# Four-layer graph network on one core: sixteen visits a turn in counting, light tiles of the relational layer in groups of four, one opening block with all loads and the first norm

### What does this kernel compute?

```
h = relu(layernorm(x));  x = x + filter(h)       # THETA = (0.5, 0.3, 0.2, 0.1)
    deg = segment_sum(1, dst);  dis = clip(deg, 1) ** -0.5;  out = 0.5 * h
    three times:  h = h - segment_sum((h * dis)[src], dst) * dis;  out += THETA[k] * h
h = relu(layernorm(x));  x = x + gat(h)          # 8 heads, softmax over the edges of a target
h = relu(layernorm(x));  x = x + relational(h)   # 4 edge types, three rounds z1, z2, z3
    xw[t] = z @ W[t];  norm = deg^-0.5[row] * deg^-0.5[col] * edge_weight
    z = leaky_relu(segment_sum(xw[edge_type, col] * norm, row) + b);  result (x + z1 + z2 + z3) / 4
h = relu(layernorm(x));  x = x + attention(h)    # q[src] . k[dst], edge terms, softmax by target
```

### Which lines change?

1. Opening: `setup`, `clear_list`, `load_edges` and the filter's norm become one block, `opening`. SyncE issues all loads and then the stores of the pads, which GpSimd awaits only before its first send; ScalarE does scale, shift and relu of the norm in one instruction a window, where VectorE took two.
2. Counting: a turn of the loops on VectorE and TensorE holds two halves of eight visits; windows are rounded up to sixteen visits; the ring holds two groups of eight instead of four, and its place is a constant. The bank of a visit comes from a matmul of its own instead of from the key. The degree sums move from ahead of the counting to behind it, after the last store of counts.
3. Relational layer: of the 17 steps of sixteen light tiles, 16 are placed as 64 groups of four tiles, written out, nearly one after each dense step; the last step stands after dense step 77 of 84 in a loop. The 16 loops with bounds from registers are gone.

```diff
-SHARES = 16
+FIXED = 16
...
-def load_edges(k, io, edges, unsorted):
+def opening(k, io, h, pad, edges, unsorted):
 
 
     node, wgt, rows, rows1 = edges
+    EVEN, ODD, MEAN, DIFF = 1, 4, 0, 3
     with ExitStack() as ctx:
         beyond = k.sb(ctx, "next_dst", [P, 1], I32)
         nextf = k.sb(ctx, "next_dst_f", [P, 1])
         dst = k.sb(ctx, "flag_dst", [P, EC])
         back = k.sb(ctx, "flag_back", [P, EC])
         steps_back = k.sb(ctx, "steps_back", [P, 1])
-        s_z, s_dst, s_ld, s_cv, s_back, s_n = (k.sem("edge_pads_set"), k.sem("dst_loaded"), k.sem("edges_loaded"),
-                                               k.sem("flag_v"), k.sem("steps_back_counted"),
-                                               k.sem("steps_back_summed"))
+        stat = k.sb(ctx, "ln0_stat", [P, W, 6])
+        root = k.sb(ctx, "ln0_root", [P, 2, W])
+        s_z, s_dst, s_ld, s_cv, s_back, s_n, s_x, s_io, s_pad, s_v, s_var, s_std, s_ready, s_out, s_set, s_eps = (
+            k.sem(name) for name in ("edge_pads_set", "dst_loaded", "edges_loaded", "flag_v", "steps_back_counted",
+                                     "steps_back_summed", "x_loaded", "iotas_made", "pad_made", "ln0_v", "ln0_var",
+                                     "ln0_std", "ln0_ready", "ln0_normed", "constants_made", "eps_made"))
         pads = slice(E - (P - 1) * EC, EC)
         last = P - 1
+        full = N // P
+        of = lambda n: stat[:, :, n]
 
         def vector(v):
             v.memset(node[96:P, 1, pads], PAD_DST).then_inc(s_z, 1)
             v.memset(beyond[:, :], PAD_DST).then_inc(s_z, 1)
+            v.memset(k.x[:, full, :], 0.0).then_inc(s_z, 1)
             v.memset(node[96:P, 0, pads], NP).then_inc(s_z, 1)
             v.memset(node[96:P, 2, pads], 0).then_inc(s_z, 1)
             v.memset(wgt[96:P, pads], 0.0).then_inc(s_z, 1)
             v.memset(rows1[:, TE // P, :], 0.0).then_inc(s_z, 1)
             v.memset(rows[:, 0, TE // P, :], 0).then_inc(s_z, 1)
             v.memset(rows[:, 1, TE // P, :], PAD_DST).then_inc(s_z, 1)
+            v.memset(k.ones[:, :], 1.0).then_inc(s_set, 1)
+            v.memset(k.eps[:, :], EPS).then_inc(s_eps, 1)
+            v.wait_ge(s_io, 2)
+            v.tensor_scalar(k.ident[:, :], k.iota[:, :], k.pid[:, 0:1], None, ALU.is_equal).then_inc(s_set, 1)
+            v.tensor_scalar(k.before[:, :], k.iota[:, :], k.pid[:, 0:1], None, ALU.is_gt).then_inc(s_set, 1)
+            v.wait_ge(s_set, 3)
+            v.tensor_copy(k.ident16[:, :], k.ident[:, :]).then_inc(s_set, 1)
             step = Chain(v, s_cv)
             v.wait_ge(s_dst, 16 * (LOADS_BY_EDGE + 2))
             step(v.tensor_copy(dst[:, :], node[:, 1, :]))
@@ -488,12 +463,48 @@
             step(v.tensor_tensor(back[:, 0:EC - 1], dst[:, 0:EC - 1], dst[:, 1:EC], ALU.is_gt))
             step(v.tensor_tensor(back[:, EC - 1:EC], dst[:, EC - 1:EC], nextf[:, :], ALU.is_gt))
             v.tensor_reduce(steps_back[:, 0:1], back[:, :], AXX, ALU.add).then_inc(s_back, 1)
+            v.wait_ge(s_x, 32)
+            for w in range(W):
+                v.bn_stats(stat[:, w, :], k.x[:, w, :]).then_inc(s_v, 1)
             v.wait_ge(s_n, 1)
             step(v.tensor_copy(unsorted[:, :], k.ps[6][0:1, 0:1]))
+            step = Chain(v, s_v)
+            step.n = W
+            v.wait_ge(s_v, W)
+            step(v.tensor_tensor(of(MEAN), of(EVEN), of(ODD), ALU.add))
+            step(v.tensor_tensor(of(DIFF), of(EVEN), of(ODD), ALU.subtract))
+            step(v.tensor_tensor(of(EVEN + 1), of(EVEN + 1), of(ODD + 1), ALU.add))
+            step(v.scalar_tensor_tensor(of(DIFF), of(DIFF), D / 4.0, of(DIFF), ALU.mult, ALU.mult))
+            v.tensor_tensor(root[:, 0, :], of(EVEN + 1), of(DIFF), ALU.add).then_inc(s_var, 1)
+            step(v.tensor_scalar(of(MEAN), of(MEAN), -0.5, None, ALU.mult))
+            v.wait_ge(s_std, 1)
+            step(v.reciprocal(root[:, 0, :], root[:, 1, :]))
+            v.tensor_tensor(of(MEAN), of(MEAN), root[:, 0, :], ALU.mult).then_inc(s_ready, 1)
+            v.wait_ge(s_ready, 1)
+
+        def scalar(act):
+            act.wait_ge(s_eps, 1)
+            act.wait_ge(s_var, 1)
+            act.activation(root[:, 1, :], root[:, 0, :], ACT.Sqrt, bias=k.eps[:, 0:1], scale=1.0 / D).then_inc(s_std, 1)
+            act.wait_ge(s_ready, 1)
+            for w in range(W):
+                act.activation(h[:, w, :], k.x[:, w, :], ACT.Relu, bias=stat[:, w, MEAN:MEAN + 1],
+                               scale=root[:, 0, w:w + 1]).then_inc(s_out, 1)
+            act.wait_ge(s_out, W)
 
         def tensor(pe):
+            pe.wait_ge(s_set, 1)
             pe.wait_ge(s_back, 1)
             pe.matmul(k.ps[6][:, 0:1], k.ones[:, :], steps_back[:, 0:1], start=True, stop=True).then_inc(s_n, 1)
+
+        def gpsimd(pool):
+            pool.iota(k.iota[:, :], [[1, P]], base=0, channel_multiplier=0,
+                      allow_small_or_imprecise_dtypes=True).then_inc(s_io, 1)
+            pool.iota(k.pid[:, :], [[1, 1]], base=0, channel_multiplier=1,
+                      allow_small_or_imprecise_dtypes=True).then_inc(s_io, 1)
+            pool.memset(pad[:, :, :], 0.0).then_inc(s_pad, 1)
+            pool.wait_ge(s_pad, 1)
+            pool.memset(pad[:, :, 1:2], -1.0).then_inc(s_pad, 1)
 
         def sync(sp):
             sp.wait_ge(s_z, 2)
@@ -503,15 +514,22 @@
                              io["dst"][0:last * EC].rearrange("(p e) -> p e", e=EC)[1:last, 0:1]).then_inc(s_dst, 16)
                 sp.dma_start(beyond[last - 1:last, :],
                              io["dst"][last * EC:last * EC + 1].rearrange("(p e) -> p e", p=1)).then_inc(s_dst, 16)
-            sp.wait_ge(s_z, 8)
+            sp.wait_ge(s_z, 3)
+            sp.dma_start(k.x[:, 0:full, :], rows_in(io["x"][0:full * P, :])).then_inc(s_x, 16)
+            sp.dma_start(k.x[0:N - full * P, full, :], io["x"][full * P:N, :]).then_inc(s_x, 16)
+            sp.wait_ge(s_z, 9)
+            load_tiles(sp, rows[:, 1, :, :], io["dst"], s_ld)
+            load_tiles(sp, rows[:, 0, :, :], io["src"], s_ld)
             load_by_edge(sp, node[:, 0, :], io["src"], s_ld)
             load_by_edge(sp, node[:, 2, :], io["edge_type_4"], s_ld)
             load_by_edge(sp, wgt, io["edge_weight"], s_ld)
-            load_tiles(sp, rows[:, 1, :, :], io["dst"], s_ld)
-            load_tiles(sp, rows[:, 0, :, :], io["src"], s_ld)
             load_tiles(sp, rows1, io["edge_weight1"].rearrange("e a -> (e a)"), s_ld)
+            sp.wait_ge(s_pad, 2)
+            view = k.list_src[0:TT * P, :].rearrange("(c p e) r -> c p e r", c=CH, e=TT // CH)
+            for c in range(CH):
+                sp.dma_start(view[c], pad[:, :, :]).then_inc(k.s_list_pads, 16)
             sp.wait_ge(s_ld, 16 * (LOADS_BY_EDGE * 3 + LOADS_TILES * 3))
-        in_one_block(k, {"vector": vector, "tensor": tensor, "sync": sync})
+        in_one_block(k, {"vector": vector, "scalar": scalar, "tensor": tensor, "gpsimd": gpsimd, "sync": sync})
...
-VISITS = -(-(TE + BLOCKS + W * (BATCH - 1)) // P) * P
-AHEAD = 4
+HALVES = 2
+TURN = BATCH * HALVES
+VISITS = -(-(TE + BLOCKS + W * (TURN - 1)) // P) * P
 TO_KEY = 32
...
-        self.outs = [(what, c) for what in ("off", "block", "key", "src") for c in range(len(self.CHUNKS))]
+        self.outs = [(what, c) for what in ("off", "key", "src", "bank") for c in range(len(self.CHUNKS))]
...
         step(v.tensor_copy(self.table[:, :], self.packed[:, :]))
-        for i in range(2 * n, 4 * n):
-            ps, cols = self.number(i)
-            v.wait_ge(self.s_out, i + 1)
-            v.tensor_copy((self.key if i < 3 * n else self.low_src)[:, cols], ps).then_inc(self.s_taken, 1)
-        v.wait_ge(self.s_taken, 4 * n)
-        self.degrees(v, step)
         v.nop(nofuse=True).then_inc(self.s_z, 1)
 
-    def degrees(self, v, step):
-
+    def degrees(self, v):
+
+        step = Chain(v, self.s_dv)
+        self.stored(v)
         k, C7 = self.k, TILE_COLS // P
...
         pe.wait_ge(self.s_up, 1)
-        pe.wait_ge(self.s_taken, len(self.outs))
+        pe.wait_ge(self.s_row, (W + 1) * PER_WINDOW)
...
     def one_hots(self, v):
-        every = v.value_load(self.group_i[0:1, W:W + 1], min_val=1, max_val=VISITS // BATCH)
+        every = v.value_load(self.group_i[0:1, W:W + 1], min_val=1, max_val=VISITS // TURN)
         with v.Fori(0, every) as m:
-            v.wait_ge(self.s_used, m + 1)
-            v.nop(nofuse=True)
-            at = bass.ds(m % AHEAD, 1)
-            for n in range(BATCH):
-                v.tensor_scalar(self.hot_aj[:, at, n, :].rearrange("p a c -> p (a c)"),
-                                self.at_aj[:, :, :].rearrange("p a j -> p (a j)"),
-                                self.key[:, bass.ds(m * BATCH + n, 1)], None, ALU.is_equal)
-            v.tensor_tensor(self.hot_s[:, at, :, :].rearrange("p a n c -> p (a n) c"),
-                            bc(self.low_src[:, bass.ds(m * BATCH, BATCH)].unsqueeze(2), [P, BATCH, P]),
```

(132 more changed lines are left out.)

113 lines of the change are left out of this document (35 added, 78 removed).

### Where does the old version spend its time?

The page is one execution under the profiler, slowest core; times in us unless marked ns, Lnnn a source line. Parts: engine busy times, 40 slices in busy tenths (PEclk is TensorE's granted clock), DMA queues, the critical chain, the costliest instruction groups (busy, mean ns, idle before and its releaser), DMA issues. The chain is left out here.

```text
span 5792.1 us, 85813 instructions
## 1 busy us (share of the span) xinstructions
PE 4101.7 (71%) x17759; PEld 2666.2 (46%) x17760; DVE 3108.0 (54%) x7734; ACT 793.1 (14%) x2460; POOL 3367.6 (58%) x3325
## 2 busy tenths in 40 slices
PE   5977778799968788884765887987987544444431
PEld 5862222299934444442554444444454333333321
DVE  5977665599465665556677211211221555555555
ACT  1210011120012122222000100100100122222210
POOL 0047777788357777773300476476466277777751
PEclk9996665599978988896998898998998755555555
DMA  4320122377657777774544676766776533333331
GB/s 121 98 77 13 47 70 81 117 259 272 233 162 208 217 210 213 213 210 131 171 145 130 247 241 202 266 239 200 266 239 209 151 82 82 82 82 82 82 76 58
DMA packets 551062, 909.56 MB, mean 157 GB/s; under 512 B 100547, under 2 KB 388024, under 8 KB 511620
## 3 DMA queue, kind: packets, MB, share of 16 engines
q1 hardware_dynamic: 445086, 741.64, 39.5%
q0 software_dynamic: 105824, 165.90, 12.5%
HBM read 680.58 MB, written 226.65 MB: 157 GB/s over the span
## 5 line engine op out<-in xcount | busy, mean ns | idle before, releaser
L2825 POOL DMA_INDIRECT l_gathered<-l_table,l_st x816 | 773.7, 948 | 859.4 <-issue 782.1
L440 POOL DMA_INDIRECT by_src<-src_rec,src_pos x784 | 935.2, 1193 | 527.7 <-DVEq L353 289.0
L2016 POOL DMA_INDIRECT l_edges_by_src<-l_by_src,l_edges_st x816 | 789.2, 967 | 359.7 <-issue 221.9
L2016 POOL DMA_INDIRECT l_edges_by_src<-l_q,l_edges_st x816 | 771.7, 946 | 347.4 <-issue 244.4
L2095 PE MATMUL psum<-l_rows,l_edges_hot_t 128*128 x1632 | 443.6, 453 | 558.3 <-DVE l_scores L2964 533.1
L2894 PE MATMUL psum<-l_blocks,l_rows 128*128 128x512 f32 (+1 forms) x2016 | 817.9, 566 | 2.3 <-ACT l_rows L2836 2.3
L1914 PE MATMUL psum<-pair_hot_weight,pair_hot_dst 128*128 128x512 f32 x1200 | 652.1, 686 | 161.8 <-DVE pair_hot_dst L1904 156.8
L2853 DVE TENSOR_SCALAR l_hot<-iota,l_loc,l_weight 128x128 f32<-128x128 f32 x816 | 222.3, 357 | 922.1 <-PE psum L2910 872.2
L2095 PEld LDWEIGHTS psum<-l_rows,l_edges_hot_t 128*128 128x128 f32 x1632 | 379.5, 330 | 626.6 <-issue 626.6
L2894 PEld LDWEIGHTS psum<-l_blocks,l_rows 128*128 128x128 f32 x2016 | 374.3, 199 | 419.7 <-issue 414.9
L1138 PE MATMUL psum<-hot_block,hot_low_src 128*128 x1080 | 403.7, 485 | 149.3 <-issue 143.1
(11 more groups left out here) (502 smaller groups left out, 5078.9 us busy)
## 6 DMA issues: line engine op xcount, KB each, us to landing
l_blocks<-pair_blocks SPq DMA_DIRECT2D x216, 1024.0 KB
l_counts<-counts SPq DMA_DIRECT2D x67, 1600.0 KB
pair_blocks<-pair_block SPq DMA_DIRECT2D x75, 1024.0 KB
l_edges_loc<-loc_by_tile SPq DMA_DIRECT2D x416, 128.0 KB, 3.0
l_rows<-l_edges_by_src SPq DMA_DIRECT2D x204, 256.0 KB
l_sum_rows<-l_rows SPq DMA_DIRECT2D x204, 256.0 KB, 2.6
counts<-count_rows SPq DMA_DIRECT2D x25, 1600.0 KB
attr_space<-in_edge_attr SPq DMA_DIRECT2D x14, 1568.0 KB
```

Of the source, the lines that this page charges most:

```text
L440: pool.indirect_dma_start(table, bass.IndirectOffsetOnAxis(ap=pos[:, e:e + 1], axis=0), rec[:, e, :], None).then_inc(s_out[g % R], 16)
L2016: pool.indirect_dma_start(a[:, r, g, :], None, table_src, bass.IndirectOffsetOnAxis(ap=st[:, r, g:g + 1], axis=0))\
L2825: pool.indirect_dma_start(sent[:, p, g, :], None, by_type, bass.IndirectOffsetOnAxis(ap=st[:, p, g:g + 1], axis=0))\
```

### How fast was the old version?

| | |
|---|---|
| median of 3 runs | 5793.46 us (5789.57 to 5799.27) |
| the profiled execution: time, span | 5793.98 us, 5792.1 us |
| busy: TensorE, weight loads, VectorE, ScalarE, GpSimd | 71%, 46%, 54%, 14%, 58% |
| mean granted TensorE clock | 0.785 |
| end of the three opening blocks | 47.1 us |
| places of the edges ready, first send by GpSimd; last send | 348.2 us; 1521.2 us |
| degree sums (TensorE and VectorE), then first visit | 410.3 us to about 455 us; 460.5 us |
| last visit; last copy of counts; first counts loaded again | 1133.8 us; 1138 us; issued 1144.4 us |
| first and last matmul of the filter | 1151.7 us; 1582.4 us |
| relational layer: first projection; first and last light tile | 3205.4 us; 3254.1 us, 4486.7 us |
| light tiles and visits | 272 light tiles a round, 1080 visits (135 groups) |

### What happened to the run time?

Faster: a run takes 1.1% less time than it did.

The changed kernel takes 5732.06 us (median, 5723.43 to 5736.44) beside 5795.45 us (5789.57 to 5801.37) for the kernel before in the same series: the ratio is 0.9889, with a 95% interval of 0.9876 to 0.9901. It is faster by 63 us or 1.1%, clear of the noise, where 160 us (2.8%) were forecast and the range began at -80 us. Counted at a margin of 2%, that is the same time, to which the forecast gave a chance of 0.02. The profiled execution has a span of 5736.6 us.

The account below looks back on a forecast made before the run. Three stages bound differently, with TensorE's 356 us and GpSimd's 340 us nearly level in a relational round; savings of 135 + 18 + 8 + 14 = 175 us, shaded to 160 us: likeliest 5635 us, 8 in 10 between 5560 and 5715 us.

Parts of the forecast that it names:

- the three stages: Relational layer, counting and opening: each bound differently, with nothing beside them hiding a gain except GpSimd's sends, ending about 70 us before the filter.
- the 40 us that I forecast for the front of the kernel: Savings ahead of the relational layer: counting 18 us, degree sums 8 us, opening 14 us.
- Counting, forecast -18 us: Counting loops: half the turns about 0.7 us shorter, -50 us over 71; rounding windows up to sixteen adds 32 us.
- The extra groups: Counting: rounding windows up to sixteen visits adds about eight groups of 4 us, +32 us.
- The way to a slower kernel that I named: Gathers already set relational rounds, and the shallow ring costs counting +57 us instead of -18 us: about 5828 us; slower 0.05.
- Degree sums behind the counting: Sums leave the 49 us before counting and return behind it with 38 us exposed: -8 us with the norm gone.
- Opening, forecast to end at 33 instead of 47 us: Start of the kernel: 47 us become about 33, -14 us.
- Relational layer, forecast -135 us: Three relational rounds: of TensorE's 62 us of waits a round, 17 us stay, so 3 x 45 = 135 us saved.
- the wait that stays: Relational rounds: 17 us of TensorE's 62 us of waits a round remain as waits for gathers.

### Why was the prediction wrong: the direction held, the size did not?

**Main cause.** The change brings 63 us because the relational layer's 101 us (measured alone on the kernel before, ratio 0.9832) are the whole gain and the front of the kernel gives 33 to 36 us of it back. The front had become faster where I looked: the last visit came at 948 us instead of 1134 us and the last matmul of the filter at 1434 us instead of 1582 us. But GpSimd sends the edges to their places in a DRAM list in the same block (784 indirect DMAs), and its last send moved from 1521 to 1616 us, behind the filter. The next layer started at 1633.6 us instead of 1597.1 us. With three of every seven sends the changed kernel started that layer at 1443.6 us: a gain of 190 us is hidden behind the sends. On the kernel before, leaving out the same sends moved that start by 2 us only.

**Why the sends got slower.** In the counting VectorE stood idle for 240 of 674 us before and for 104 of 536 us now, and its instructions hold the sends. GpSimd's busy time in the 784 sends rose by 100 us (935 to 1035 us), and all of it arose in the counting. Alone a send takes 0.96 us, with 0.30 us of issue ahead of it. A send that begins in a VectorE instruction with two tensor inputs ends 0.83 us behind that instruction's end; where eight one-input instructions follow at once, it ends 0.13 us behind those, and takes 2.70 us, one for each 3.0 us of VectorE. A send that begins among the one-input instructions is not held: the 74 such sends in the new counting took at most 1.10 us. With the one-input instructions replaced by one of two inputs and 3.48 us a half, sends took 4.24 us and the last one came at 1903 us; with VectorE made to pause in each half, everything else kept, the mean was 1.06 us and the last send came at 1418 us.

The Trainium skill's page "SBUF — State Buffer", section "Who interferes with whom", says that a VectorE instruction with two SBUF inputs contends with a GpSimd instruction that reads SBUF. A send reads its positions and its rows from there, and the trace agrees: begun 0.08 us behind the start of the 3.48 us instruction, it was held to 0.84 us behind its end. The Trainium skill infers there beside this that descriptor generation needs the write side, which would leave it free; for these sends the measurement decides. The Trainium skill also says there that VectorE in a 2-port mode and GpSimd use one pair of ports, held for a whole instruction. The trace agrees in part: a send from 699.31 to 702.01 us ends 0.13 us behind eight one-input instructions that ran from 699.94 to 701.88 us. The mode of these instructions stands in no trace, and why they hold a send that was already held and not one that begins among them stays open.

**The steps, one by one.**

1. Nothing runs beside the three stages "that would hide a gain except the sends of GpSimd, which end about 70 us ahead of the filter". This is the step that failed. I took the sends' end as fixed at 1521 us and gave their slowing no term; it moved to 1616 us, and the 40 us that I forecast for the front of the kernel became a loss of 33 to 36 us. The slack was 61 us (1521.2 to 1582.4 us), so even with unchanged sends a filter that ended 148 us sooner could have given at most about 60 us, and the sends depend on the very engine that the change speeds up.
2. Counting, forecast -18 us: it became 138 us shorter (673 to 536 us between first and last visit). The extra groups were as forecast, 7 more. Not foreseen was that eight visits fell from 3.02 us to 1.81 us. The place in the ring is a constant now, and TensorE's register operations in the visits fell from 2160 to 1136. At a granted clock of 0.50 that gives 0.17 us: 3.02 us for eight visits before, 2.85 us after. At a granted clock of 1.00 it gives 1.0 us: three groups of the kernel before ran at that clock and took 2.80 to 2.87 us (the one at 477.17 us took 2.80 us), 98 of the 142 groups of the new kernel did and took 1.80 us (median). So the old form of the visits could hardly use the faster clock. The mean granted clock over 600 to 800 us rose from 0.61 to 0.85 as the visits moved closer: more time at 2.4 GHz than at 1.2 GHz. How much of the denser visits is owed to the loop of two halves was not separated.
3. The way to a slower kernel that I named, relational rounds set by the gathers and a short ring that makes TensorE wait for VectorE in the counting: the wait exists (110 us in all), but the counting still became faster. The gathers do set the rounds, at 411 and 405 us instead of 439 us, so only a part of the waits went.
4. Degree sums behind the counting: their move brought the first visit forward by 48.4 us (of which 5 us are the opening's), and the filter's first matmul now comes 55.0 us behind the last visit instead of 17.9 us, 37 us exposed beside 38 us forecast. That leaves 6 us beside the 8 us forecast (the forecast's own 49 us less 38 us are 11 us). The term was right and, like all in front of the sends, without effect.
5. Opening, forecast to end at 33 instead of 47 us: it ended at 39.9 us. GpSimd's first send is 5.0 us earlier.
6. Relational layer, forecast -135 us: -101 us alone; in the trace of the full change -82 us to the last light tile and 11 us more behind it, as four dense steps fewer trail. The mechanism was right; the term that was mis-sized is the wait that stays, 17 us a round in the forecast and 42 us measured (126 us in three rounds). TensorE's busy time fell by 33 us too, at a granted clock of 0.95 instead of 0.91. I set TensorE's 356 us of a round beside GpSimd's 340 us of gathers as if they began together. GpSimd's first gather starts 36 us behind the first projection in the first round and 30 us in the others, and 36 us pass from its last gather to the next round, so its path is 411 and 405 us, which is what the rounds take, instead of 439 us. With a quarter of the gathers left out, TensorE worked without a pause, the round took 346 us, and the kernel 5548 us: GpSimd's pace is what now bounds these rounds.

### What carries over to other kernels?

An engine off the critical path must be given its new duration, not its old end: ask which of its resources the faster engine holds. Here a VectorE that seldom pauses stretched GpSimd's 784 sends by 100 us and turned a gain of 148 us at the end of the filter into a loss of 36 us at the start of the next layer. And when work is woven finer between two engines, the bound of a round is the slower engine's full path, with the stretch before it may start and the stretch behind its end, not its busy time.

### What did the runs show of the hardware?

- A GpSimd indirect DMA instruction takes 0.94 to 0.96 us with 0.30 us ahead of it, 1.25 us in all, as long as VectorE is idle. Begun among one-input VectorE instructions it took at most 1.10 us, and begun in a two-input one it ended 0.83 us behind it, so up to 4.24 us while VectorE runs 3.48 us instructions back to back. The page of the profile shows the hold as busy time of GpSimd, and names no wait.
- Gathers that mostly fetch one and the same row of DRAM seem to be slow: with four sevenths of the edges gone from the list, whose places keep row 0, the rounds of the relational layer took 456 and 454 us instead of 411 and 405 us. At 3200 to 4450 us the changed kernel so cut showed a DMA share of 0.93 at 221 GB/s instead of 0.75 at 250 GB/s. On the kernel before, with the same cut, a gather took 6.6 us to land instead of 2.9 us (median). That it is the one row was not tested by other rows in its place. Which part of the memory or the queues limits there was not tried.
- Closing TensorE's gaps paid twice here: with a quarter of the gathers left out, the relational layer lost its 126 us of waits and 62 us of matmul time besides, and the mean granted clock at 3240 to 3600 us was 0.99 against 0.96.
- A faster clock can lie unused: eight visits of the kernel before took 3.02 us at a granted clock of 0.50 and 2.80 to 2.87 us at 1.00; with half the register operations they took 2.85 and 1.80 us.
